# Second attention spread evenly over its heads, and the scan of batch 0 moved into its first attention

### Which function is being tuned?

```python
x = x + attn(layernorm(x))       # first attention: 32 heads of 16, 8 groups of keys and values
# selective scan over a context of 256 features, 512 channels, 16 states, gated by layernorm(x)
def scan_part(ctx, z):
    xc = causal_conv4(in_proj_w @ ctx)
    u = silu(xc + conv_b)
    dt_lo, Bm, Cm = split(x_proj_w @ u)            # 16, 16 and 16 rows
    delta = softplus(dt_proj_w @ dt_lo + dt_proj_b)
    for t in range(512):
        state = state * exp(delta[t, :, None] * A) + (delta[t] * u[t])[:, None] * Bm[t]
        y[t] = state @ Cm[t]
    return (y + D * u) * silu(z)
x = x + scan_part(ctx, layernorm(x))
# second attention: 16 heads of 128, rotary positions, causal; then 4 experts, the top 2 mixed
h = x + attention2(layernorm(x, ln1))
x = h + moe(layernorm(h, ln2))
```

### What was edited?

- Second attention: the V projection does one, one and two row tiles in three successive steps, and the output projection two, one and one. Queries and keys are projected a head ahead (`project_qk(s + 1, ...)`), between the three turns. The exponentials have two buffers (`pf_at(h, t)`), their sums are inverted in the step that made them, and the lo half of a head's output is made by VectorE straight from PSUM, without the float32 copy.
- Batch 0: its 32 scan units move from `run(alone)` into `run(first)`, with memory of their own (`mem_first`). Their products are summed by GpSimd in SBUF (before: by TensorE in PSUM). The decays go to SBUF (before: PSUM).
- The constants are loaded inside `run(alone)`, in the order of use; four of the 24 weight chunks are split there, the other 20 in `run(first)` with two raw buffers (before: four).
- The four softplus of a batch are made in one piece: all Abs and Relu, one Exp, one Ln.

```diff
+def v_units(s):
+
+
+    return {0: (0,), 1: (1,), 2: (2, 3), 3: ()}[s % G2] if s < H2 else ()
+
+
+def wo_units(s):
+
+
+    if s == STEPS - 1:
+        return [(H2 // G2 - 1, t) for t in range(T)]
+    g, k = divmod(s - G2 - 3, G2)
+    return [(g, t) for t in {0: (0, 1), 1: (2,), 2: (3,), 3: ()}[k]] if 0 <= g < H2 // G2 - 1 else []
+
+
 def ring_a_units(s):
 
 
-    out = []
-    for i in range(T):
-        if s < H2 and i < 2:
-            out.append(("qk", s, i))
-        if s in WO_STEP:
-            out.append(("wo", WO_STEP[s], i))
-    return out
+    wo = [("wo", g, t) for g, t in wo_units(s)]
+    return wo + [("qk", s + 1, w) for w in range(2 if s + 1 < H2 else 0)]
 
 
 W_AT = {}
...
-SPLIT_EARLY = 3
-SPLIT_AT = {2 * _i: SPLIT_EARLY + _i for _i in range(NCH - SPLIT_EARLY)}
+NCH_ALONE = 4
+SPLIT_LAG = 1
...
+N_FIRST = 2 * (QC + 1) + JCOLS + NCOLS + T * 3
+FIRST_EARLY = 2 * (QC + 1)
+SCAN_FIRST = [[_n] for _n in range(FIRST_EARLY)]
+_n = FIRST_EARLY
+for _j in range(JCOLS + NCOLS):
+    _k = FIRST_EARLY + min(NUNIT - FIRST_EARLY, (_j + 1) * (NUNIT - FIRST_EARLY) // 36)
+    SCAN_FIRST.append(list(range(_n, _k)))
+    _n = _k
+assert _n == NUNIT
+
+
+ScanMem = namedtuple("ScanMem", "dl du bx da bb cb c_row qf qres on rec")
...
-        of, at = carve(at, [S])
+        at += S
         op0 = at
...
-        rother = (halves(rtmp), pf[:, 0:2, S // 2:S])
+        rother = (halves(rtmp), halves(turned_in))
+        pf_off = ((0, P, 3 * P, 6 * P), (more0 + 3 * P, 14 * P, more0, 10 * P))
+
+        def pf_at(h, t):
+
+            return region[:, pf_off[h % 2][t]:pf_off[h % 2][t] + P * (t + 1)]
+
 
...
+        mem_later = ScanMem(dl, du, bx, da, bb, cb, PS[:, 5], qf, qres, on, rec)
+        ht_f = ht[:].rearrange("p q k n -> p (q k n)").bitcast(F32).rearrange("p (i k n) -> p i k n", i=2, k=2)
+        mem_first = ScanMem(carve(at_hm, [EC, S])[0], carve(at_gf, [EC, S])[0], carve(0, [2, NE, S])[0],
+                            hid[:].rearrange("p (i j) n -> p i j n", i=2), carve(at_on, [2, S])[0],
+                            carve(at_on + 2 * S, [S])[0], PS[:, 7], carve(onp0, [2, S])[0],
+                            carve(onp0 + 2 * S, [2, S])[0], ht_f[:, 0], ht_f[:, 1])
...
+            scans = SCAN_FIRST if first else SCAN_BESIDE if scan_beside else []
+            scans = scans + [[]] * (max(STEPS, N_FIRST) - len(scans))
+            scanning = first or scan_beside
...
-                    def project(s):
-
-                        g = s // G2
-                        for i in range(G2):
-                            if s % G2 == 0:
-                                n = CHUNK_AT["v", g]
-                                if i == 0:
-                                    chunk_there(pe, n)
-                                dst = bank_w()
-                                for k in range(KC):
-                                    last = pe3(dst, feat(k, i), lambda q: pair[:, n % NRING, q, D * k:D * (k + 1)],
-                                               k == 0, k == KC - 1)
-                                last.then_inc(*W.one())
-                            if i < 2:
-                                n = CHUNK_AT["qk", s // 2]
-                                if i == 0:
-                                    chunk_there(pe, n)
-                                dst = bank_a()
-                                o = P * (2 * (s % 2) + i)
-                                for k in range(KC):
-                                    last = pe3(dst, lambda q: pair[:, n % NRING, q, D * k + o:D * k + o + P],
-                                               feat(k), k == 0, k == KC - 1)
-                                last.then_inc(*A.one())
-                            if s in WO_STEP:
-                                project_out(WO_STEP[s], i)
-                            if i == 2 and s >= 3:
-                                values(s - 3)
+                    def project_v(s, t):
+
+                        n = CHUNK_AT["v", s // G2]
+                        if t == 0:
+                            chunk_there(pe, n)
+                        dst = bank_w()
+                        for k in range(KC):
+                            last = pe3(dst, feat(k, t), lambda q: pair[:, n % NRING, q, D * k:D * (k + 1)],
+                                       k == 0, k == KC - 1)
...
-                        for i in range(NUNIT):
-                            s, u = divmod(i, NU)
-                            pe.wait_ge(s_["prod_done"], i + 1)
-                            for j in range(NE):
-                                last = nc.tensor.matmul(PS[:, Y_BANKS[NE * u + j]], identf[:], bx_at(i)[:, j],
-                                                        start=s == 0, stop=s == DS - 1)
-                            last.then_inc(s_["y_acc"], 1)
                         return
 
                     if attend:
+                        for w in range(2):
+                            project_qk(0, w)
                         for s in range(STEPS):
-                            if s < H2:
-                                project(s)
-                            elif s >= 3:
+                            vs, wos = v_units(s), wo_units(s) if s < STEPS - 1 else []
+                            ahead, turning = s + 1 < H2, 2 <= s < H2 + 2
+                            if vs:
+                                project_v(s, vs[0])
+                            if 1 <= s <= H2:
+                                scores(s - 1)
+                            if len(vs) > 1:
+                                project_v(s, vs[1])
+                            if s >= 3:
                                 values(s - 3)
-                            for t in range(T):
-                                if 2 <= s < H2 + 2 and t < len(TURNS):
-                                    turn(s - 2, t)
-                                if t == 0 and 1 <= s <= H2:
-                                    scores(s - 1)
+                            if turning:
+                                turn(s - 2, 0)
+                            if wos:
+                                project_out(*wos[0])
+                            elif ahead:
+                                project_qk(s + 1, 0)
+                            if turning:
+                                turn(s - 2, 1)
+                            if len(wos) > 1:
+                                project_out(*wos[1])
+                            elif ahead:
+                                project_qk(s + 1, 0 if wos else 1)
+                            if turning:
+                                turn(s - 2, 2)
+                            for w in range(2 - len(wos), 2 if ahead else 0):
...
-                    def softplus(e):
+                    def steps_raw(e):
 
                         src = full_b()
-                        k = e % 2
-                        if e >= 2:
-                            act.wait_ge(s_["delta_done"], e - 1)
-                        nc.scalar.activation(spt[:, k, 0], src[:, 0], ACT.Abs, bias=col("dt_b", e)).then_inc(*own.one())
-                        nc.scalar.activation(spt[:, k, 2], src[:, 0], ACT.Relu, bias=col("dt_b", e)).then_inc(*Bf.one())
+                        nc.scalar.activation(spa[:, e], src[:, 0], ACT.Abs, bias=col("dt_b", e)).then_inc(*own.one())
+                        nc.scalar.activation(dl_out[:, e], src[:, 0], ACT.Relu, bias=col("dt_b", e)).then_inc(*Bf.one())
+
+                    def softplus():
+
                         act.wait_ge(*own.now())
-                        nc.scalar.activation(spt[:, k, 1], spt[:, k, 0], ACT.Exp, scale=-1.0).then_inc(*own.one())
+                        nc.scalar.activation(spa, spa, ACT.Exp, scale=-1.0).then_inc(*own.one())
                         act.wait_ge(*own.now())
-                        nc.scalar.activation(spt[:, k, 0], spt[:, k, 1], ACT.Ln, bias=col("one", 0)).then_inc(s_["sp_log"], 1)
+                        nc.scalar.activation(spa, spa, ACT.Ln, bias=col("one", 0)).then_inc(s_["sp_log"], 1)
 
...
+                    def turn_out(h, i):
+
+                        act.wait_ge(s_["w_full"], W_AT["turn", h, i] + 1)
+                        if h:
+                            act.wait_ge(s_["o_full"], h)
+                        kts = TURNS[i]
+                        at = PT_AT[kts[0]] + P * kts[0]
+                        n = sum(S - P * kt for kt in kts)
+                        nc.scalar.activation(pt[:, at:at + n], PS[:, 6, 0:n], ACT.Copy).then_inc(s_["w_free"], 1)
 
                     def normalised(h):
...
+                            for k in states_in(s + 1):
+                                load_b(k)
                             if 2 <= s < H2 + 2:
                                 normalised(s - 2)
-                            if s < H2 and s % G2 == 0:
-                                values_in(s, 0)
+                            vs = v_units(s)
+                            if vs:
+                                values_in(s, vs[0])
```

(173 more changed lines are left out.)

310 lines of the change are left out of this document (156 added, 154 removed).

### What did one profiled run look like?

The page is one execution under the profiler, slowest core; times in us unless marked ns, Lnnn a source line. Parts: engine busy times, 40 slices in busy tenths (PEclk is TensorE's granted clock), DMA queues, the critical chain, the costliest instruction groups (busy, mean ns, idle before and its releaser), DMA issues. The chain is left out here.

```text
span 2952.7 us, 28285 instructions
## 1 busy us (share of the span) xinstructions
PE 2269.2 (77%) x9770; PEld 1008.9 (34%) x9936; DVE 1766.4 (60%) x2500; ACT 1346.6 (46%) x2276; POOL 1257.1 (43%) x648
## 2 busy tenths in 40 slices
PE   2455876788767985788867887688858887699979
PEld 0111113344442322344433223344434222344444
DVE  3795747866765736866664645786674662543431
ACT  3423765544533555444542455454543354244432
POOL 0565553976822012876742011696672111221221
PEclk8796877899978997899978998799978898899979
DMA  2229862222232111322214112322215002211211
GB/s 85 57 59 312 288 206 102 73 73 79 72 66 72 19 59 46 116 72 79 72 42 89 40 37 58 103 72 79 79 43 109 30 12 72 75 58 58 67 45 57
DMA packets 72316, 238.46 MB, mean 81 GB/s; under 512 B 10400, under 2 KB 26272, under 8 KB 52464
## 3 DMA queue, kind: packets, MB, share of 16 engines
q1 hardware_dynamic: 46832, 152.76, 17.4%
q10 hardware_dynamic: 25344, 83.90, 8.9%
HBM read 190.35 MB, written 41.68 MB: 79 GB/s over the span
## 5 line engine op out<-in xcount | busy, mean ns | idle before, releaser
L1890 DVE TENSOR_REDUCE nm<-PS 128x1 f32<-128x512 f32 x512 | 333.1, 682 | 209.1 <-PE PS L937 206.5
L1420 POOL TENSOR_TENSOR region<-region 128x1024 f32<-128x1024 f32 x128 | 358.5, 2808 | 120.8 <-DMA region<-xd_d 107.9
L1460 POOL TENSOR_TENSOR region<-region 128x512 f32<-128x512 f32 x128 | 238.9, 1874 | 283.3 <-DVE region L1644 283.3
L1329 ACT ACTIVATE region<-PS 128x1024 f32<-128x1024 f32 x256 | 257.8, 1023 | 191.9 <-PE PS L948 189.6
L369 PE MATMUL PS<-ht,pair 128*128 128x512 bf16 x708 | 280.0, 395 | 46.2 <-ACT region L1170 23.4
L370 PE MATMUL PS<-ht,pair 128*128 128x512 bf16 x763 | 300.8, 394 | 6.8 <-DVE hid L1725 2.8
L371 PE MATMUL PS<-ht,pair 128*128 128x512 bf16 x761 | 298.5, 392 | 0.3
L1614 DVE TENSOR_TENSOR_SCAN region<-region 128x1024 f32<-128x1024 f32 x96 | 279.2, 2908 | 20.9 <-ACT region L1132 19.7
L1407 POOL TENSOR_TENSOR ys<-ys,region 128x1024 f32<-128x1024 f32 x96 | 250.2, 2608 | 13.5 <-DVE region L1622 13.5
L948 PE MATMUL PS<-region 99*128 99x512 bf16 x512 | 197.9, 407 | 61.4 <-ACT region L1329 56.2
L937 PE MATMUL PS<-region 96*128 96x512 bf16 x512 | 213.2, 422 | 39.0 <-DVE nm L1890 23.9
(11 more groups left out here) (221 smaller groups left out, 4351.7 us busy)
## 6 DMA issues: line engine op xcount, KB each, us to landing
pair<-pair_d SPq DMA_DIRECT2D x96, 1024.0 KB, 4.9
region<-xd_d ACTq DMA_DIRECT2D x128, 256.0 KB, 3.8
pair_d<-pair ACTq DMA_DIRECT2D x24, 1024.0 KB, 4.9
region<-stk_d SPq DMA_DIRECT2D x120, 128.0 KB, 5.3
pair<-chunks ACTq DMA_DIRECT2D x12, 1024.0 KB, 7.6
stk_d<-region SPq DMA_DIRECT2D x20, 384.0 KB, 3.2
hid<-chunks ACTq DMA_DIRECT2D x6, 1024.0 KB, 7.9
region<-chunks ACTq DMA_DIRECT2D x6, 1024.0 KB, 8.3
```

The lines of the kernel that those rows point to most:

```text
L1329: nc.scalar.activation(pt1[:, n % 2, q - 1:q + 1], src, ACT.Exp, scale=SCALE1).then_inc(*Bf.one())
L1420: nc.gpsimd.tensor_tensor(bx_at(i), du[:, NE * u:NE * (u + 1)], bb[:, s % 2].unsqueeze(1).to_broadcast([P, NE, S]), ALU.mult).then_inc(s_[ ...
L1460: nc.gpsimd.tensor_tensor(halves(qr[:, s % 2, w]), halves(rp[:, w]), rother[w], ALU.add).then_inc(s_["rope_f"], 1)
L1890: nc.vector.tensor_reduce(nm1[:, c % 2, i:i + 1], src, AX.X, ALU.max, negate=True).then_inc(*Af.one())
```

### What were the times without the change?

| | value |
|---|---|
| median of 3 runs | 2952.52 us |
| profiled execution: time, span | 2954.48 us, 2952.7 us |
| mean granted TensorE clock | 0.884 |
| busy of TensorE, VectorE, ScalarE, GpSimd | 2269.2, 1766.4, 1346.6, 1257.1 us |
| loading and splitting of constants | 0 to 28 us |
| batch 0's front part (projection, convolution, softplus) | 28 to 96 us |
| batch 0's scan by itself | 96 to 218 us |
| batch 0's first attention and gate | 218 to 503 us |
| second attention of batch 0, with batch 1's scan | 505 to 825 us |
| second attention of the last batch, no scan | about 2560 to 2800 us |
| one table load of ScalarE; one `out_lo` subtraction of GpSimd | 1283 ns; 1321 ns |

### Faster or slower?

Run time went down by 3.4%.

The changed kernel takes 2857.1 us (median of 4 runs, 2854.78 to 2861.12) against 2955.13 us before in the same comparison: a ratio of 0.9664, interval 0.964 to 0.9688. The profiled execution has a span of 2853.9 us, 98.8 us less than before. Barriers divide both kernels into stages, and each second-attention loop ends with its last product with the values.

| stretch | before, us | after, us | difference |
|---|---|---|---|
| constants and batch 0's front part and, before, its scan alone | 218.9 | 76.8 | -142.1 |
| batch 0's first attention and gate, after with the scan inside | 271.1 | 436.8 | +165.7 |
| second attention, batch 0, 1, 2 (with a scan beside it) | 332.3, 333.0, 333.0 | 299.1, 298.0, 300.1 | -33.2, -35.0, -32.9 |
| second attention, last batch (no scan) | 281.4 | 258.4 | -23.0 |
| what follows those four loops, together | 1183.0 | 1184.7 | +1.7 |

The account below looks back on a forecast made before the run. It took the second-attention loop to be bound by engines waiting for each other, and batch 0's first attention to become bound by GpSimd. Gains of 96 + 5 + 57 + 10 = 168 us gave 2785 us, range 2730 to 2860.

Parts of the forecast that it names:

- The second attention with a scan beside it: Second-attention loops of three batches: each goes from 320 to 288 us, 32 us less, three times for 96 us.
- the waits that the prediction named: Batch 0's second-attention loop: TensorE's transposes wait 20.8 us for bank 6, 19.4 us for exponentials; most of that goes.
- The last batch: Second-attention loop without a scan, read as 240 us with TensorE busy 224 us: 5 us gained.
- the step that failed: Batch 0: scan stretch of 122 us and 10 us of constants saved, first attention 75 us longer: 57 us gained.
- The prediction's own way to a slower kernel: VectorE keeps second attention at 320 us, GpSimd stretches first attention by 170 us: about 2990 us; slower 0.04.
- GpSimd's price: Batch 0's first attention: 2.8 us per input product plus 2.6 us per sum, 32 times 5.4 us, 174 us.
- The table loads: Softplus: fewer table loads, 1.28 us each, give an estimated 10 us.

### Why the prediction came out 72 us low, but inside its range

**The second attention with a scan beside it: the size was right, the cause only in part.** The prediction took 32 us off each of three loops because TensorE's transposes waited for PSUM bank 6 and for exponentials behind VectorE's scan. By the traces the three loops shortened by 33, 35 and 33 us, and those waits fell from 20.8 and 19.4 us to 3.5 us and nothing. Over their true lengths the loops had taken 332 to 333 us, where the prediction read 320. These loops are where the measured outcome comes from: the four of the second attention gave 124 us, and everything else together cost 25. The main cause is the even spread of the projections together with the second buffer of exponentials: with both taken away the gain is gone.

The two were tried apart and together. With the V and output projections of four heads back in one step, and nothing else changed, the kernel took 2952.8 us, nearly the old time, and a loop 328 us, not 299. With one buffer of exponentials alone, and ScalarE's order to match, it took 2914.7 us and a loop 317 us. With both undone it took 3052.0 us and a loop 353 us, 20 us more than before the change. So the even spread is the larger part, and without the two the rest of the change makes the loop slower.

But with both undone the transposes waited only 5.3 us for bank 6 and never for exponentials, in the slowest loop of all. So removing the waits that the prediction named is not enough for the gain. The time went to other waits: TensorE's projections waited 27.3 us for VectorE's rotary products, against 3.3 us in the changed kernel. That 32 us were named and 33 came is partly luck. VectorE's reciprocals, made a step earlier, then waited 51.9 us for exponentials, against 11.7 us before the change; they are the likely reason for the 20 us, but no run put them back.

**The last batch: right in sign, too small.** It was put at 5 us, because TensorE was busy 224 of 240 us at full clock. The window of 240 us left out both ends of the loop. Over its true length it took 281.4 us with TensorE busy for 255.6, and it fell to 258.4 us with 250.4 busy: a gain of 23.0 us, 18 of them waits.

**Batch 0: the step that failed.** The prediction had the scan's own stretch of 122 us and 10 us of the constants disappear, and the first attention grow by 75 us, bound by GpSimd at 5.4 us a unit (32 units are 173 us; it wrote 174): a gain of 57 us. The stretches ahead of the first attention shortened by 142.1 us, but the first attention grew by 165.7 us, and the move cost 23.6 us. The prediction's own way to a slower kernel had this growth, 170 us, and put it down to GpSimd.

With the scan put back in a stretch of its own, with its decays in PSUM and its sums on TensorE as before, the kernel took 2824.5 us. The scan cost 127.7 us there, and inside the first attention the same scan cost 159.5 us. The weight chunks, with two raw buffers, were unchanged in that run, and the first attention took 277.3 us, so they are not the cause.

GpSimd's price was nearly right: 5.67 us a unit. What the sum missed is, first, VectorE, which has the scans and products there. Its busy time in that stage is 170.6 us without the scan and 340.1 with it, and the stage grew by nearly that difference. From 130 to 380 us, VectorE was busy for 220 and GpSimd for 216 of 250 us. VectorE's idle time had lain between the row maxima that TensorE waits for; those waits grew to 115 us, and were 16 us with the scan put back by itself.

Second, the sum kept the durations of the rows, while GpSimd and VectorE hold each other up. A scan took 2.28 us in its own stretch with the decays in PSUM, and 3.55 us on average in the first attention with the decays in SBUF, 41 us more for the 32. Behind a GpSimd operation that had started 0.33 us before it, a scan with both operands in SBUF took 4.43 us; with its decays in PSUM, and the same GpSimd operation as far ahead, it took 2.28 us. With five scans changed in this way, four of which became shorter, 8.6 us in all, the stage shortened by 9.8 us. With GpSimd's sums cut away the stage shortened by 50 us for 80 us of GpSimd's work, and VectorE, with the same program, was busy 40 us less. The Trainium skill, SBUF — State Buffer, "Who interferes with whom", says that a VectorE instruction with two SBUF inputs contends with a GpSimd instruction that reads SBUF, and that the port pair they share is "an exclusive lock". The traces agree: a scan that started inside a GpSimd operation ended 2.15 us after it, in 4.43 us in all.

How the rest of the 159.5 us divides stays open. VectorE's work was never cut by itself, and TensorE's same matmuls took 217.2 us at a mean granted clock of 0.64, against 184.5 us at 0.77 with the scan outside; whether that lengthened the stage was not tried.

**The table loads: not seen as a gain.** 10 us were put down for fewer table loads of the softplus. The changed kernel has 72 table loads in place of 93. Ten of the 21 that went stood in what follows the loops, where batches 2 and 3 have their softplus, and that took 1183.0 us before and 1184.7 after: 13 us less of table loads on ScalarE gave nothing there. The others went from the two stretches of batch 0 and were not measured apart.

Term by term, expected and had: 96 and 101 us for the three loops, 5 and 23 for the last, 57 and -24 for batch 0, 10 and -2 for the rest; in sum 168 us expected and 98.8 measured by the spans. That the time of 2857.1 us fell inside the range, whose upper end is 2860, is luck: it took the 18 us by which the last batch had been put too low. The overlapped constants, with two raw buffers, and the softplus in one piece are together worth 8 us: up to the end of the first attention the kernel took 490.0 us before, and 481.8 us with the scan alone again and these kept.

### What carries over to other kernels?

Before work is moved beside other work to use idle engines, add up every engine that the work touches, and price each operation as it runs beside the others: here a scan on VectorE with both operands in SBUF and an operation of GpSimd took turns, so that a scan of 2.28 us took 4.43 us. Where engines run in program order through one pipeline, level the work of each step first; here the same matmuls spread over more steps gave more than the extra buffer. A wait that stands in the profile tells where time is lost, but not that the loop gets shorter when it goes: look for the wait that would take its place. An earlier read of a result probably pays only if its producer is made earlier too.

### What did the runs show that had not been expected?

- In the second attention, the second buffer of exponentials and the even spread of the projections are worth 18 and 29 us a loop if one is missing, and 54 us if both are; the rest of the change, without them, costs 20 us a loop against the kernel before.
- Beside a GpSimd operation of 2.61 us that started 0.33 us earlier, a scan took 4.43 us with both operands in SBUF and 2.28 us with one in PSUM. The scan's busy time in the trace includes the time that it is held up, so VectorE's share of busy time overstates its work.
- The gain in the loops came with more VectorE time: its busy time there rose from 238.6 to 262.2 us with 13 instructions more. The scans in the loop of batch 0 rose from a mean of 2908 to 3425 ns; why was not tried.
